# Mixture-of-experts stage: up-projections three experts ahead, token counts by matmuls, rotated queries stored once

**Profiler page.** One profiled execution on the slowest core, in us unless ns is written; L12 is line 12 of the kernel. 1 busy time (PEld: TensorE's weight loads), 2 busy tenths in 40 slices (PEclk: granted clock), 3 DMA queues, 4 the chain that ended last, 5 costly groups with the idle time before them and its releaser, 6 DMA issues.

```text
span 1218.3 us, 27937 instructions
## 1 busy us (share of the span) xinstructions
PE 1101.8 (90%) x10106; PEld 835.3 (69%) x10106; DVE 862.1 (71%) x2486; ACT 814.3 (67%) x1915; POOL 349.4 (29%) x345
## 2 busy tenths in 40 slices
PE   5999999999999999999899995988888888888866
PEld 3787878888878788889577663665556556556645
DVE  6655656565656565656423647999999999999964
ACT  3666676667666666750234443998889989989943
POOL 1884645546464545504000302010000000000033
PEclk8999999999999999999699996997999999999989
DMA  6222222222232232200111044022310202100001
GB/s 164 60 70 65 75 62 60 58 77 67 60 75 72 71 77 71 70 20 21 40 35 36 27 142 62 1 41 88 66 30 17 45 2 45 31 16 6 2 5 35
DMA packets 35322, 62.87 MB, mean 52 GB/s; under 512 B 4811, under 2 KB 18147, under 8 KB 35187
## 3 DMA queue, kind: packets, MB, share of 16 engines
q1 hardware_dynamic: 35186, 61.09, 20.7%
HBM read 27.39 MB, written 7.47 MB: 29 GB/s over the span
## 4 chain that ended last, share of the span: by engine, by line
PE 57%; DVE 18%; issue 11%; ACT 6%; POOL 5%; DMA 2%; SPq 1%; ACTq 0%; POOLq 0%; DVEq 0%
PE pT L1295 12%; PE pO L1218 12%; PE pS L1256 10%; DVE Zb L973 9%; PE pS L1362 5%; PE pT L1166 3%; ACT probs L742 3%; DVE Sm L988 3%; PE pT L1375 3%; PE pS L1330 2%; PE pT L1170 2%; ACT PT L722 1%; PE pS L1461 1%; DVE stats L833 1%; POOL Kl L609 1%
## 5 line engine op out<-in xcount | busy, mean ns | idle before, releaser
L1295 PE MATMUL pT<-cst,probs 128*128 128x128 f32 x2304 | 367.1, 286 | 53.7 <-ACT probs L742 50.5
L1295 PEld LDWEIGHTS pT<-cst,probs 128*128 128x128 f32 x2304 | 255.9, 142 | 148.5 <-ACT probs L742 100.1
L742 ACT ACTIVATE probs<-probs,nmax 128x128 f32<-128x128 f32 (+7 forms) x256 | 198.7, 776 | 130.5 <-DVE nmax L983 129.6
L722 ACT COPY PT<-pT 128x512 f32<-128x512 f32 (+3 forms) x576 | 263.8, 481 | 15.5 <-PE pT L1295 14.5
L983 DVE CUSTOM_DVE_ANT_0 probs<-pS,causal_wide 128x128 f32<-128x128 f32 (+7 forms) x256 | 192.2, 751 | 91.4 <-PE pS L1256 83.8
L1218 PE MATMUL pO<-PT,V 128*64 128x128 f32 (+1 forms) x4608 | 233.4, 281 | 1.9 <-DVE attnT L942 1.1
L742 ACT ACTIVATE probs<-Sm,nmax 128x128 f32<-128x128 f32 (+7 forms) x256 | 199.5, 779 | 51.3 <-DVE nmax L988 46.4
L1218 PEld LDWEIGHTS pO<-PT,V 128*64 128x64 f32 (+1 forms) x4608 | 181.2, 114 | 35.5 <-issue 20.1
L973 DVE TENSOR_SCALAR Zb<-pS 128x128 bf16<-128x128 f32 (+7 forms) x256 | 192.7, 753 | 12.8 <-PE pS L1262 12.4
L988 DVE CUSTOM_DVE_ANT_0 Sm<-pS,Zb 128x128 f32<-128x128 f32 (+7 forms) x256 | 193.4, 755 | 4.5
L566 POOL TENSOR_TENSOR rstd<-rstd,power 128x4 f32<-128x4 f32 x32 | 32.6, 1019 | 533.3 <-DVE rstd L840 533.3
(11 more groups left out here) (189 smaller groups left out, 1337.9 us busy)
## 6 DMA issues: line engine op xcount, KB each, us to landing
wq_t<-factors SPq DMA_DIRECT2D x32, 256.0 KB, 4.0
Qs<-Ql SPq DMA_DIRECT2D x30, 256.0 KB, 3.8
Kh<-Kh SPq DMA_DIRECT2D x30, 256.0 KB, 3.6
Kl<-Kl SPq DMA_DIRECT2D x30, 256.0 KB, 4.6
split_q<-parts SPq DMA_DIRECT2D x18, 256.0 KB, 3.5
KS<-split_k SPq DMA_DIRECT2D x24, 192.0 KB
QS<-split_q SPq DMA_DIRECT2D x8, 512.0 KB
w1s<-in_w SPq DMA_DIRECT2D x16, 128.0 KB, 2.3
```

Source lines behind the costliest of these rows:

```text
L722: nc.scalar.copy(PT[:, g % 2, h, k0 * P:(k0 + nk) * P], pT[r % TBANKS][:, 0:nk * P])\
L742: nc.scalar.activation(probs[:, i % NPROB, 0:n], src[:, 0:n], ACT.Exp, bias=nmax[:, i % 4:i % 4 + 1], scale=-1.0, accum_out=total).then_in ...
L1295: m = nc.tensor.transpose(pT[r % TBANKS][:, kt * P:(kt + 1) * P], probs[:, item % NPROB, (k0 + kt) * P:(k0 + kt + 1) * P], ident)
```

**Old kernel.**

| what | value |
|---|---|
| measured, median of 3 | 1220.21 us |
| profiled execution, span | 1218.3 us |
| TensorE matmul busy | 1101.8 us (90%) |
| VectorE / ScalarE / GpSimd busy | 862.1 / 814.3 / 349.4 us |
| matmul busy and granted clock, 572 to 582 us | 5.74 of 10 us, 0.92 |
| the same, 582 to 592 us | 8.35 of 10 us, 0.50 |
| the same, 592 to 602 us | 9.18 of 10 us, 0.89 |
| the same, 602 to 612 us | 10.00 of 10 us, 0.66 |
| the same, 612 to 702 us | every 10 us full, 1.00 |
| the same, 702 to 712 us | 7.70 of 10 us, 1.00 |
| the same, 732 to 742 us | 2.33 of 10 us, 0.77 |

**Task.**

```python
# layer 0: attention (16 heads of 64, causal), then the experts
logits = xf @ router_w + router_b            # 2048 tokens, 8 experts
topk_p, topk_i = jax.lax.top_k(softmax(logits), 2)
# rank of a token within its expert; beyond the capacity it is dropped
keep = rank < cap
h = gelu(buf @ w1 + b1)                      # 128 -> 256, exact gelu
eo = h @ w2 + b2                             # 256 -> 128
out = sum of eo * normalised topk_p over the kept experts
x = x + layernorm(out)
# layer 1: rotary attention, 16 heads of 8, then a ternary feed-forward
q, k = rope(x @ wq), rope(x @ wk)
attn = softmax(causal(q @ k.T / sqrt(8)))
```

**Modification.** Logits and up-projections are interleaved: the first two experts' ups use only the first two banks and stand among the transposes and logits; the third stands ahead of the rank matmuls; later `up(m+3)` stands ahead of `down(m)`, with four `hT` buffers in place of two. The tile counts are 15 accumulating matmuls in place of a chain of additions. Each part of q is stored once in place of three times, the parts of k five times in all in place of three, and the stacks are loaded in six transfers in place of five. The order of the splits and the places of the stores change.

```diff
-        hT = at(0, "hT", [P, 2, FC0, S])
+        hT = at(0, "hT", [P, AHEAD + 1, FC0, S])
...
# SyncE
-                    for to in [split_q[:, k, j, :, cols] for j in range(PARTS)] if i % 2 == 0 else [split_k[:, k, :, cols]]:
+                    for to in [split_q[:, k, :, cols]] if i % 2 == 0 else [split_k[:, n, :, cols] for n in range(k, 2 * PARTS - 1, PARTS)]:
                         sp.dma_start(to, part_of(i)[:, k, :]).then_inc(part_stored, 16)
+            def next_up(m):
+                sp.wait_ge(up_done, (m - 1) * per_batch)
+                sp.dma_start(w1s[:, m % 2, :], w1[m % E, :, :]).then_inc(ld_w1[m % 2], 16)
+
+            for m in range(2, AHEAD + 2):
+                next_up(m)
             for m in range(2, B * E):
-                e = m % E
-                if m == B * E - 1:
-                    store(0, (0,))
-                    store(1, (0,))
-                sp.wait_ge(up_done, (m - 1) * per_batch)
-                sp.dma_start(w1s[:, m % 2, :], w1[e, :, :]).then_inc(ld_w1[m % 2], 16)
-                if m == B * E - 1:
-                    store(0, (1, 2))
-                    store(1, (1, 2))
+                if m + AHEAD < B * E:
+                    next_up(m + AHEAD)
                 sp.wait_ge(down_done, (m - 1) * (S // BANK))
-                sp.dma_start(w2s[:, m % 2, :, :], w2[e, :, :].rearrange("(c p) d -> p c d", p=P)).then_inc(ld_w2[m % 2], 16)
+                sp.dma_start(w2s[:, m % 2, :, :], w2[m % E, :, :].rearrange("(c p) d -> p c d", p=P)).then_inc(ld_w2[m % 2], 16)
+                if m == E + 5:
+                    store(0, range(PARTS))
+                if m == E + 6:
+                    store(1, range(PARTS))
...
-                for lo, hi in ((0, 64), (64, STACK)):
-                    sp.dma_start(QS[lo:hi, half % 2, :, :], q_rows[lo:hi, :, :]).then_inc(ld_stack[half % 2], 16)
-                for i in range(PARTS):
-                    sp.dma_start(KS[i * (PARTS * DH1):(i + 1) * (PARTS * DH1), half % 2, :, :], k_rows).then_inc(ld_stack[half % 2], 16)
+                for r in range(PARTS):
+                    rows = slice(r * PARTS * DH1, (r + 1) * PARTS * DH1)
+                    k_rows = split_k[heads, r:r + PARTS, :, cols].rearrange("h j d s -> (j d) h s")
+                    sp.dma_start(QS[rows, half % 2, :, :], q_rows).then_inc(ld_stack[half % 2], 16)
+                    sp.dma_start(KS[rows, half % 2, :, :], k_rows).then_inc(ld_stack[half % 2], 16)
...
# ScalarE
+            for u in range(per_batch):
+                gelu(0, u)
+            gelu(1, 0)
+            gelu(1, 1)
+            tokens_in(3)
+            gelu(1, 2)
+            gelu(1, 3)
             act.wait_ge(r_, 2)
             nc.scalar.activation(ex[:, :, :], lg[:, :, :], ACT.Exp).then_inc(ex_ready, 1)
...
-            for m in range(1, B * E):
+            for m in range(AHEAD, B * E):
+                if m == E + AHEAD + 3:
+                    part(0, 0)
+                    gelu(m, 0)
+                    gelu(m, 1)
+                    part(0, 1)
+                    gelu(m, 2)
+                    gelu(m, 3)
+                    part(1, 0)
+                    part(1, 1)
+                    continue
                 gelus(m)
...
# VectorE
-            for n in range(1, NT):
-                dve.wait_ge(r_, 7 + n)
-                nc.vector.tensor_tensor(before[:, n, :], before[:, n - 1, :], sel0[:, n - 1, :], ALU.add).then_inc(r_, 1)
...
             rotate("add", 0)
+            left(0, 0)
+            left(0, 1)
+            rotate("add", 1)
             sums(E + 3, (0, 1))
-            rotate("add", 1)
-            left(0, 0)
             left(1, 0)
+            left(1, 1)
             sums(E + 4, (0, 1))
-            left(0, 1)
-            left(1, 1)
             sums(E + 5, (0, 1))
...
# TensorE
-            up(0)
-
+            tokens(0)
+            tokens(1)
+            logits(0)
+            logits(1)
+            tokens(2)
+            for u in range(3):
+                pe.wait_ge(yn_ready[1], u + 1)
+                up_unit(0, u)
+            logits(2)
+            pe.wait_ge(yn_ready[1], NB)
+            up_unit(0, 3)
+            up_unit(1, 0)
+            up_unit(1, 1)
+            tokens(3)
+            up_unit(1, 2)
+            up_unit(1, 3)
+            logits(3)
...
-            pe.wait_ge(r_, 8 + NT)
-
-            nc.tensor.matmul(bank[5][:, 0:NT * E], upperb[:, :], selb[:, :, :], start=True, stop=False)
-            nc.tensor.matmul(bank[5][:, 0:NT * E], onesb[:, :], beforeb[:, :, :], start=False, stop=True).then_inc(rank_done, 1)
+            up(2)
+            pe.wait_ge(r_, 8)
+            nc.tensor.matmul(bank[5][:, 0:NT * E], upperb[:, :], selb[:, :, :], start=True, stop=False, skip_group_check=True)
+            for n in range(1, NT):
+                m = nc.tensor.matmul(bank[5][:, n * E:NT * E], onesb[:, :], selb[:, 0:NT - n, :],
+                                     start=False, stop=(n == NT - 1), skip_group_check=True)
+            m.then_inc(rank_done, 1)
...
             for m in range(B * E):
-                if m + 1 < B * E:
-                    up(m + 1)
+                if m + AHEAD < B * E:
+                    up(m + AHEAD)
```

More of the change, by code:

```diff
@@ L51 @@
 QUEUED = 4
+AHEAD = 3
 NMASK = 3
@@ L58 @@
 STACK = PARTS * PARTS * DH1
-STORED = 16 * (PARTS * PARTS + PARTS)
+STORED = 16 * (PARTS + 2 * PARTS - 1)
 KIB = 1024
@@ L224, in build @@
         yn = at(136, "yn", [P, 2, TPB, D])
-        hT = at(0, "hT", [P, 2, FC0, S])
+        hT = at(0, "hT", [P, AHEAD + 1, FC0, S])
         acc = at(32, "acc", [P, NT, D])
         wgT = at(40, "wgT", [E, T])
-        router = at(48, "router", [P, 8, NT, E])
-        lg, ex, top, before, wgt, sel0, sel1, keep = (router[:, n, :, :] for n in range(8))
+        router = at(48, "router", [P, 7, NT, E])
+        lg, ex, top, wgt, sel0, sel1, keep = (router[:, n, :, :] for n in range(7))
         idx = at(52, "idx", [P, NT, 8], U32)
         selb = at(53, "selb", [P, NT, E], BF16)
-        beforeb = at(54, "beforeb", [P, NT, E], BF16)
         attn1T = at(0, "attn1T", [P, B, G1, S])
@@ L305, in build @@
         rsb0 = wq_t[:, :, :].rearrange("p t f -> p (t f)")
-        split_q = nc.dram_tensor("split_q", (HEADS, PARTS, PARTS, DH1, T), BF16, kind="Internal").ap()
-        split_k = nc.dram_tensor("split_k", (HEADS, PARTS, DH1, T), BF16, kind="Internal").ap()
+        split_q = nc.dram_tensor("split_q", (HEADS, PARTS, DH1, T), BF16, kind="Internal").ap()
+        split_k = nc.dram_tensor("split_k", (HEADS, 2 * PARTS - 1, DH1, T), BF16, kind="Internal").ap()
         factors = nc.dram_tensor("factors", (CH0 * B, HPC, S), F32, kind="Internal").ap()
@@ L367, in split_step_of @@
         def split_step_of(i, j):
-            return 2 * j + i + 1 if i < 2 else 2 * i + j + 1
+            return 2 * i + j + 1
         def down_bank(m, j):
@@ L509, in stacks @@
                 heads, cols = slice(g * HPG, (g + 1) * HPG), slice(b * S, (b + 1) * S)
-                q_rows = split_q[heads, :, :, :, cols].rearrange("h i j d s -> (i j d) h s")
-                k_rows = split_k[heads, :, :, cols].rearrange("h j d s -> (j d) h s")
-                for lo, hi in ((0, 64), (64, STACK)):
-                    sp.dma_start(QS[lo:hi, half % 2, :, :], q_rows[lo:hi, :, :]).then_inc(ld_stack[half % 2], 16)
-                for i in range(PARTS):
-                    sp.dma_start(KS[i * (PARTS * DH1):(i + 1) * (PARTS * DH1), half % 2, :, :], k_rows).then_inc(ld_stack[half % 2], 16)
+                q_rows = split_q[heads, :, :, cols].rearrange("h i d s -> (i d) h s")
+                for r in range(PARTS):
[3 more added lines that the diff above has]
+                    sp.dma_start(KS[rows, half % 2, :, :], k_rows).then_inc(ld_stack[half % 2], 16)
             sp.wait_ge(part_stored, STORED)
@@ L687, in part @@
                 if i == 3 and j == 0:
-                    act.wait_ge(part_stored, STORED + 16 * PARTS * PARTS)
+                    act.wait_ge(part_stored, STORED + 16 * PARTS)
                 if j == 0:
@@ L771, in _, with tokens_in, gelu @@
             attention(0)
-            copies_T(1)
+            def tokens_in(j):
+                act.wait_ge(tr_done[1], j + 1)
+                nc.scalar.copy(xnT[:, j * BANK:(j + 1) * BANK], bank[4 + j]).then_inc(xnT_ready[1], 1)
+            def gelu(m, u):
+                f, j = u % FC0, u // FC0
+                act.wait_ge(up_done, m * per_batch + u + 1)
+                nc.scalar.activation(hT[:, m % (AHEAD + 1), f, j * BANK:(j + 1) * BANK], bank[u % 4 if m < E else u % 2], ACT.Gelu,
+                                     bias=b1s[:, m % E, f:f + 1]).then_inc(h_ready, 1)
+            act.wait_ge(ld_w, 16 * 12)
+            tokens_in(0)
+            tokens_in(1)
+            tokens_in(2)
+            for u in range(per_batch):
[5 more added lines that the diff above has]
+            gelu(1, 3)
             act.wait_ge(r_, 2)
@@ L780, in gelus @@
                 for u in range(per_batch):
```

(58 more changed lines are left out.)

**Effect.** New time over old: 0.9932, so faster.

The changed kernel took 1213.6 us (median of 8 runs, 1209.02 to 1214.93) against 1221.12 us for the kernel before (8 runs, 1216.65 to 1226.68): a ratio of 0.9932, 95% interval 0.9913 to 0.9952. That is 7.5 us less by the medians. The profiled execution fell from a span of 1218.3 to 1212.6 us.

What follows compares the result with a forecast made beforehand. TensorE, full at the full clock from the first down-projection to the experts' end, was taken as the bound. Experts end 4 + 5.58 + 3.44 = 13 us earlier, less 1.4 us: 11.5 us net, 1209 us, range 1204 to 1215.

Steps and rivals of the forecast that it cites:

- fill the 5.22 us: At the last bank's layer norm: ups of experts 0 and 1 need only the first two banks and fill TensorE's 5.22 us wait.
- should keep the clock up: Behind the last layer norm: filling ups avoid the 0.50 clock, where ups took 6.36 and 5.58 us against 3.44.
- the loop about 4 us sooner: Start of the experts' loop, before at 607.30 us: about 4 us earlier, with three ups done in place of one.
- 13 us in all: TensorE's end of the experts: about 4 + 5.58 + 3.44 = 13 us earlier, as two ups no longer follow.
- The router's shorter chain: Router: the 2.98 us chain of additions goes for small matmuls; about 2 us shorter net of a second ScalarE function-table load.
- let the third up fill the wait for the router: Ahead of the experts' loop: the third expert's up runs while TensorE waits for the router.
- logits about 2 us sooner: Ahead of the router: logits come about 2 us sooner, part of the loop's 4 us.
- The exponential's added table load: Router on ScalarE: a second function-table load, already netted in the router chain's gain of about 2 us.
- a wait of 8.4 us: End of the experts: stack waits behind the stores of k, so attention 1 waits about 8.4 us in place of 7.0.
- 13 - 1.4 = 11.5 us: Whole kernel: net gain after the longer wait at the experts' end; attention 1 itself stays.
- The other side of the forecast: Clock falls anyway, table loads cancel the counts' saving, splits and k stores delay attention 1: 1224 us; chance of slower 0.03.

**Why the direction was right and the size too large.**

**Main cause of the gain: ups in TensorE's idle time at the last layer norm.** The prediction said that the ups (an expert's first matmuls) of the first two experts fill the 5.22 us in which TensorE waits for the last bank of 512 tokens. They do. They run at 1.00 and are done before 586 us, and the first down (an expert's second matmuls) comes 5.7 us sooner for the same work done ahead of it. With all ups put back behind the logits, and everything else of the change kept, 4.71 us of the idle time came back and the kernel took 1226.75 us, 1.0028 of the kernel before, where the changed kernel takes 1213.6 us and 0.9932. The whole gain hangs on where these ups stand. That loss, 13 us, is more than the idle time: in the one execution that was traced, of 1217.33 us, the first down came 3.2 us later than in the changed kernel, and where the slower executions lost the rest stays open.

**The step that failed: "should keep the clock up", and the loop about 4 us sooner, 13 us in all.** The clock stood at 1.00 through these ups and the last logits and fell to 0.50 at 589 us, behind logits 8 columns wide, matmuls of 1 and 16 rows, four transposes and a wait of 0.54 us for ScalarE. It was back at 599 us and fell again at 606.1 us, within the bias matmuls of 8 rows. The small matmuls cost 2.2 us, the third up 2.6, the bias matmuls 0.8 and the fourth up 2.5 us more than the same matmuls at 1.00, 8.2 us together. The loop of the experts therefore started at 607.88 us, not at about 603.3 (before 607.30), and the head, all that stands ahead of the first down, gained 5.7 us, not 13.

The kernel before had lost as much: its granted clock of 0.50, 0.89 and 0.66 from 582 to 612 us is 9.5 us short of the full clock, 0.8 of them while TensorE was idle; the changed kernel's 0.85, 0.64, 0.71 and 0.95 from 582 to 622 us is 8.5 us short. So the head's gain is the filled idle time, and the gain from the clock, which made up the rest of the 13 us, did not come. With 3.44 us of full-size matmuls added behind the logits, and the order and the router's work left as they were, the clock stood at 1.00 from 586 to 614 us, and the way to the first down took 17.3 us without the added work, where the changed kernel takes 25.47: the clock took the missing part of the head. What it is worth in the kernel's time is not shown, as that kernel took 1213.27 us, added work included, and no kernel with a higher clock at this place was measurably faster than the changed one.

The Trainium skill, "TensorE: Matmul & The Clock Gate", section "Part 1: The HAM clock gate", states two clock states for this gate, 1.2 and 2.4 GHz; the trace agrees, which stands at 0.50 or at 1.00 and at a value between them only in a stretch in which it changes. In the section "HAM oscillation — how this bites in real kernels" of that page the Trainium skill tells of a kernel whose clock falls in the waits for transfers. Here it fell in a stretch with TensorE busy 3.46 of 4 us, so a row that reads busy is no proof of a clock that holds.

**The router's shorter chain did not count.** The prediction took about 2 us for the additions that went, and let the third up fill the wait for the router. VectorE had the chosen experts at 593.13 us and later waited 6.49 us for TensorE, which was at the third up, at half clock. The kernel before did not wait for the additions either: their result was ready at 598.06 us, and TensorE was at its small matmuls until 599.46 us. From its timeline and its chain of waits:

```profile
597.83 0.23 DVE L1094 CAST beforeb<-router 128x128 bf16<-128x128 f32 x1
...
599.46 0.06 PE pT L1395
```

The other part of the 4 us, logits about 2 us sooner, was nearly right: they and their bias ended at 587.12 us in place of 588.70. The exponential's added table load was there as expected, 1.28 us. (The Trainium skill, "ScalarE: Activation LUTs", section "What ACT_TABLE_LOAD costs", states about 1283 ns; the trace agrees.)

**The end: the sign of the term was wrong.** The prediction took a wait of 8.4 us between the last down and attention 1, where it had been 7.0 us. It was 4.9 us. That the stack, the first group of q and k parts that attention 1 loads, waits for the stores of k was right, and they landed at 724.06 us. But the stack's load, put at 12.3 us, took 9.1 us. And a cost came that was not foreseen: the last down waited 1.58 us for its weights, which landed 5.1 us after their issue behind those stores, where the two weight loads before took 2.1 us. With the stores issued earlier this wait went and the stack started to load 2.7 us sooner, but its load took 10.7 us and attention 1 started only 1.1 us sooner. The layout itself is neutral: with the old one the kernel took 1214.6 us, ratio 0.9944 (0.9925 to 0.9964).

**The sum.** Head 5.7 us and end 0.5 us (2.1 us less wait, 1.6 us more for the last down's weights) make up the 6.25 us by which attention 1 starts sooner in the profiled execution. The forecast was 13 - 1.4 = 11.5 us. The other side of the forecast, a clock that falls all the same, took more than half of the head's gain and not all of it. The medians say 7.5 us. The part over 6.25 us may lie in the clock of the whole execution, which is not shown: the changed kernel's eight executions had a mean granted clock of 0.968 to 0.972, and 27 of the kernel before, measured with the experiments, 0.960 to 0.969.

**What to carry to other kernels.**

Moving work into an engine's idle time paid about the length of the idle time here, 5.7 us for 5.22. A clock that is to stay up behind it is a second gain with its own price: look at the granted clock in the stretches right after the place that is filled. Full-size matmuls among the thin ones kept it up here, without a shorter time of the kernel. A step that shortens one engine's chain is worth nothing while another engine ends the wait. Ahead of the last transfer that a stage needs, look at what else is in its queue.

**What the runs showed of the hardware that was not expected.**

- Added matmuls were free: 3.44 us of them in front of the small ones left the time at 1213.27 us (without them 1213.6). In the profiled execution the clock then stayed at 1.00 and the first down came 3.2 us sooner.
- Thin matmuls alone do not bring the clock down: within the bias matmuls of 8 rows it fell to 0.50 in the changed kernel, and the same matmuls ran at 1.00 with the full-size matmuls added, and with the ups put back behind the logits. What decides it stays open.
- One kernel's executions lie up to 10 us apart with the clock. With the ups behind the logits, 1217.33 us went with a mean granted clock of 0.968 and 1226.75 to 1227.21 us with 0.958 to 0.960. A gain of 4 us in one profiled execution can be lost there: with the third up moved forward and its weights loaded in time, attention 1 started 4.5 us sooner and the span was 0.8 us longer, with two dips of the clock to 0.74 over 20 us that the changed kernel's profile does not have. What sets off these dips stays open.
